# Token shift by DMA into a ring, and the loads of two stages in the order of their use

### Which function is being tuned?

```python
def shift_token(t):                                   # twice in each layer of the local transformer
    t1, t2 = jnp.split(t, 2, axis=-1)
    t2 = jnp.pad(t2, ((0, 0), (1, 0), (0, 0)))[:, :-1]
    return jnp.concatenate([t1, t2], axis=-1)

def _layer(x, wqkv, qs, ksc, wo, lg, lb, w1, b1, w2, b2):
    h = shift_token(x)
    q, k, v = jnp.split(h @ wqkv, 3, axis=-1)         # 8 heads of 64, l2norm and rotary on q and k
    o = local_attention(q, k, v)                      # windows of 64 with one look back
    x = x + o @ wo
    h = shift_token(x)
    h = (h - h.mean(-1)) / sqrt(h.var(-1) + 1e-05) * lg + lb
    a, g = jnp.split(h @ w1 + b1, 2, axis=-1)
    return x + (a * gelu(g)) @ w2 + b2

# third sublayer: a recurrence of 512 steps
c, z, r = jnp.split(layernorm(x) @ W.T + b, 3, axis=-1)
z, r = sigmoid(z), sigmoid(r)
def step(s, inp):
    c_t, z_t, r_t = inp
    s = z_t * s + (1.0 - z_t) * tanh(c_t + r_t * (u * s))
    return s, s

# fourth: scores = softmax(x @ Wg + bg); the two best of 8 experts
h = gelu(einsum('nd,edh->enh', x, W1) + b1)
eo = einsum('enh,ehd->end', h, W2) + b2
x = x + layernorm(weighted sum of the two chosen eo)
```

### Which lines change?

In the local transformer three DMA transfers per group of four tiles (from SBUF to SBUF) now write the shifted tokens into a ring of three groups, `shifted_in`. For attention, TensorE turns a tile of the ring with one transpose instead of three shifting matmuls; in the feed-forward part, VectorE reads the ring, and TensorE's three matmuls per group are gone. `hn` and `fT` share the memory of `raw`. The loads of that stage get semaphores of their own, in the order of use, and the waits for them move to the first user. In the last function the first block's loads come ahead of W1, its turning and projecting come ahead of W1's centring, ScalarE's copies of W1 stand at every second recurrence step from step 12 on, GpSimd's memset of `xg` stands at step 52, and VectorE's order for the first block interleaves its two halves.

```diff
@@ local_transformer, SyncE
+            def shift(k, src):
+                g = k % NG
+                if k >= RING:
+                    phase, last = (k - RING) // NG, (k - RING) % NG
+                    if phase % 2:
+                        sp.wait_ge(fcen, phase // 2 * NG + last + 1)
+                    else:
+                        sp.wait_ge(hT_ps, phase // 2 * NT + 4 * last + 4)
+                to, own, older = shifted_in[:, k % RING, :, :], 8 + 4 * g, 4 * g
+                sp.dma_start(to[0:1, :, 64:P], src[P - 1:P, older:older + 4, 64:P]).then_inc(moved[k % RING], 16)
+                sp.dma_start(to[1:P, :, 64:P], src[0:P - 1, own:own + 4, 64:P]).then_inc(moved[k % RING], 16)
+                sp.dma_start(to[:, :, 0:64], src[:, own:own + 4, 0:64]).then_inc(moved[k % RING], 16)
...
+                if l == 0:
+                    sp.dma_start(masks[:, :, :], c_masks.rearrange("p (i k) -> p i k", k=P)).then_inc(masks_in, 16)
+                sp.dma_start(wo[:, :, :], w_o[one, :, :].rearrange("a (c p) n -> p (a c) n", p=P)).then_inc(attn_w, 16)
+                for g in range(NG):
+                    if l:
+                        sp.wait_ge(y_sb, (l - 1) * NG + g + 1)
+                    shift(2 * l * NG + g, Y)
...
+                sp.wait_ge(zeroed, N_ZERO)
+                for g in range(NG):
+                    sp.wait_ge(a_sb, l * NT + 4 * g + 4)
+                    shift((2 * l + 1) * NG + g, A)
@@ local_transformer, TensorE
-                    pe.matmul(ps[0:64, T_H, 0:P], Y[:, n + 8, 0:64], ident[:, :], start=True, stop=True)
-                    pe.matmul(ps[64:128, T_H, 0:P], Y[:, n + 8, 64:128], shift[:, :], start=True, stop=False)
-                    pe.matmul(ps[64:128, T_H, 0:2], Y[:, n, 64:128], carry[:, 0:2], start=False, stop=True)\
-                        .then_inc(hT_ps, 1)
+                    k = 2 * l * NG + n // 4
+                    pe.wait_ge(moved[k % RING], 48 * (k // RING + 1))
+                    pe.transpose(ps[:, T_H, 0:P], shifted_in[:, k % RING, n % 4, :], ident[:, :]).then_inc(hT_ps, 1)
...
-                def f_shift(g):
...
-                pipeline(NG, [(f_shift, 0), (f_turn, 1), (f_down, 2), (f_up, 1)])
+                pipeline(NG, [(f_turn, 1), (f_down, 2), (f_up, 1)])
@@ local_transformer, VectorE
-                rows4 = ps[:, F_H, :].rearrange("p (t d) -> p t d", d=P)
...
-                    dve.wait_ge(fh_ps, m + 1)
+                    k = (2 * l + 1) * NG + g
+                    rows4 = shifted_in[:, k % RING, :, :]
+                    dve.wait_ge(moved[k % RING], 48 * (k // RING + 1))
@@ recurrence_and_experts, SyncE
-            sp.dma_start(last_m[:, :], c_last).then_inc(loaded, 16)
-            sp.dma_start(raw1[0][:, :, :], w1_in[0:E // 2].rearrange("e d h -> d e h")).then_inc(loaded1, 16)
-            sp.dma_start(raw1[1][:, :, :], w1_in[E // 2:E].rearrange("e d h -> d e h")).then_inc(loaded1, 16)
             sp.dma_start(ident[:, :], c_ident).then_inc(loaded, 16)
             sp.dma_start(w[:, :], w_in).then_inc(loaded, 16)
...
+            sp.dma_start(last_m[:, :], c_last).then_inc(loaded1, 16)
+            sp.dma_start(wg[:, :], wg_in).then_inc(loaded1, 16)
+            sp.dma_start(raw1[0][:, :, :], w1_in[0:E // 2].rearrange("e d h -> d e h")).then_inc(loaded1, 16)
+            sp.dma_start(raw1[1][:, :, :], w1_in[E // 2:E].rearrange("e d h -> d e h")).then_inc(loaded1, 16)
+            sp.dma_start(centre_m[:, :], c_centre).then_inc(loaded2, 16)
+            sp.dma_start(notyet[:, :], c_notyet).then_inc(loaded2, 16)
+            sp.dma_start(steps[:, :], c_steps.to_broadcast([P, N_STEPS])).then_inc(loaded2, 16)
@@ recurrence_and_experts, GpSimd (CLEAR_AT = 52)
-            pool.wait_ge(new1_ps, E)
-            pool.memset(xg[:, :, :], 0.0).then_inc(xg_zeroed, 1)
             for s in range(TICKS):
+                if s == CLEAR_AT:
+                    pool.wait_ge(new1_ps, E)
+                    pool.memset(xg[:, :, :], 0.0).then_inc(xg_zeroed, 1)
@@ recurrence_and_experts, TensorE
-            for e in range(E):
-                pe.wait_ge(loaded1, 32)
-                pe.matmul(ps[:, e, :], last_m[:, :], raw1[e // 4][:, e % 4, :], start=True, stop=True).then_inc(new1_ps, 1)
-            pe.wait_ge(new1_sb, E)
-            pe.matmul(ps[:, 7, 0:E], last_m[:, :], wg[:, :], start=True, stop=True).then_inc(wg_ps, 1)
-            pe.wait_ge(wg_sb, 1)
             for h in range(GB):
                 turn_x(0, h)
                 project_z(0, h)
                 project_r(0, h)
                 project_c(0, h)
+            pe.wait_ge(loaded1, 64)
+            pe.wait_ge(xT_sb, GB)
+            for e, read in zip(range(E), (xT_sb, xT_sb, z_sb, r_sb, c_sb, z_sb, r_sb, c_sb)):
+                pe.wait_ge(read, GB if e in (0, 1, 5, 6, 7) else 1)
+                pe.matmul(ps[:, e, :], last_m[:, :], raw1[e // 4][:, e % 4, :], start=True, stop=True).then_inc(new1_ps, 1)
+            pe.wait_ge(new1_sb, E)
...
@@ recurrence_and_experts, ScalarE (W1_AT = 12)
             y_square(0, 0)
-            for e in range(E):
+            def copy_w1(e):
                 act.wait_ge(new1_ps, e + 1)
                 act.copy(new1[:, e, :], ps[:, e, :]).then_inc(new1_sb, 1)
...
             x_square(0, 0)
             y_square(0, 1)
-            x_square(0, 1)
...
             for h in range(GB):
                 copy_x(0, h)
+                if h == 0:
+                    x_square(0, 1)
...
+                if s >= W1_AT and (s - W1_AT) % 2 == 0 and (s - W1_AT) // 2 < E:
+                    copy_w1((s - W1_AT) // 2)
+                if s == W1_AT + 2 * E + 4:
+                    copy_wg()
@@ recurrence_and_experts, VectorE
-            for h in range(GB):
-                for name in ("y_total", "y_centre", "x_total", "x_centre", "y_var", "y_scale", "x_add", "x_var", "x_scale"):
-                    EARLY[name](0, h, 0, 1)
+            for name in ("y_total", "y_centre", "x_total", "x_centre", "y_var", "y_scale", "x_add"):
+                EARLY[name](0, 0, 0, 1)
+            for name in ("y_total", "y_centre"):
+                EARLY[name](0, 1, 0, 1)
             dve.wait_ge(loaded, 16 * N_LOADS)
...
+            EARLY["x_var"](0, 0, 0, 1)
+            for name in ("x_total", "x_centre"):
+                EARLY[name](0, 1, 0, 1)
+            EARLY["x_scale"](0, 0, 0, 1)
+            for name in ("y_var", "y_scale", "x_add", "x_var", "x_scale"):
+                EARLY[name](0, 1, 0, 1)
```

More of the change, by code:

```diff
@@ L39 @@
 LAYERS = 2
+RING = 3
 HID = 341
@@ L485, in local_transformer @@
 def local_transformer(nc, ps, Y, A, w_qkv, q_scale, k_scale, w_o, ln_g, ln_b, w_1, b_1, w_2, b_2,
-                      c_ident, c_shift, c_carry, c_masks, c_rot):
+                      c_ident, c_masks, c_rot):
     with ExitStack() as ctx:
@@ L494, in sem @@
             return nc.alloc_semaphore("lt_" + name)
-        ident, shift, carry = sb("ident", [P, P]), sb("shift", [P, P]), sb("carry", [P, P])
+        ident = sb("ident", [P, P])
+        shifted_in = sb("shifted_in", [P, RING, 4, P])
         ident16 = sb("ident16", [P, P], BF16)
@@ L522, in local_transformer @@
         frs = sb("frs", [P, 4])
-        cen, hn = sb("cen", [P, 4, P]), sb("hn", [P, 4, P])
-        fT = sb("fT", [P, 4 * P])
+        cen = sb("cen", [P, 4, P])
+        hn, fT = raw[:, 0:4 * P].rearrange("p (t d) -> p t d", d=P), raw[:, 4 * P:8 * P]
         gate, hid = sb("gate", [P, 2, 4 * P]), sb("hid", [P, 3, 4 * P])
         ab2 = sb("ab2", [P, 4, P])
+        moved = [sem(f"moved{n}") for n in range(RING)]
         T_H, T_QK, T_V, T_S, T_O = 0, 1, 3, 4, 6
-        F_H, F_T, F_A, F_G, F_Y = 0, 1, 2, 4, 6
-        zeroed, const_in, const16 = sem("zeroed"), sem("const_in"), sem("const16")
+        F_T, F_A, F_G, F_Y = 1, 2, 4, 6
+        zeroed, turn_in, const_in, const16 = sem("zeroed"), sem("turn_in"), sem("const_in"), sem("const16")
+        qkv_in, scale_in, masks_in = sem("qkv_in"), sem("scale_in"), sem("masks_in")
         attn_w, ffn_w, rot_ready = sem("attn_w"), sem("ffn_w"), sem("rot_ready")
@@ L544, in local_transformer @@
         oT_ps, oT_sb, wo_ps, a_sb = sem("oT_ps"), sem("oT_sb"), sem("wo_ps"), sem("a_sb")
-        fh_ps, fmean, fscaled, fcen, fsqd, fvar, feps, frstd, fhn, fT_ps, fT_sb = (
-            sem("fh_ps"), sem("fmean"), sem("fscaled"), sem("fcen"), sem("fsqd"), sem("fvar"), sem("feps"),
+        fmean, fscaled, fcen, fsqd, fvar, feps, frstd, fhn, fT_ps, fT_sb = (
+            sem("fmean"), sem("fscaled"), sem("fcen"), sem("fsqd"), sem("fvar"), sem("feps"),
             sem("frstd"), sem("fhn"), sem("fT_ps"), sem("fT_sb"))
@@ L549, in local_transformer @@
                                                        sem("ab2_sb"), sem("y_sb"))
-        N_CONST, N_ATTN_W, N_FFN_W, N_ZERO = 5, 8, 13, 7
+        N_TURN, N_SCALE, N_FFN_W, N_ZERO = 1, 6, 13, 7
         block = ctx.enter_context(nc.Block())
@@ L555, in _ @@
         def _(sp):
[L556 to L559, removed]
```

(78 more changed lines are left out.)

### What did one profiled run look like?

One profiled execution on the slowest core, in us unless ns is written; L12 is line 12 of the kernel. 1 busy time (PEld: TensorE's weight loads), 2 busy tenths in 40 slices (PEclk: granted clock), 3 DMA queues, 4 the chain that ended last, 5 costly groups with the idle time before them and its releaser, 6 DMA issues. The chain is left out here.

```text
span 1689.5 us, 35542 instructions
## 1 busy us (share of the span) xinstructions
PE 1272.9 (75%) x11722; PEld 914.3 (54%) x11786; DVE 1115.5 (66%) x2688; ACT 969.4 (57%) x2343; POOL 725.7 (43%) x760
## 2 busy tenths in 40 slices
PE   5888875999999889799999988941121567768890
PEld 3666652666666655466666655520011356667780
DVE  3676654888888746588888865535787686684043
ACT  3666644788887623588788863324454556654340
POOL 4677665455454312445455432212011324441755
PEclk9899877999999989999999999976555688888995
DMA  2000002000000000000000000020110323425751
GB/s 60 2 2 2 2 2 63 2 2 2 1 2 2 1 29 1 15 2 2 2 2 2 1 2 1 1 69 26 57 50 5 100 75 118 132 89 158 221 165 54
DMA packets 58810, 64.30 MB, mean 38 GB/s; under 512 B 9886, under 2 KB 38664, under 8 KB 58632
## 3 DMA queue, kind: packets, MB, share of 16 engines
q1 hardware_dynamic: 54535, 53.63, 10.7%
q0 software_dynamic: 4096, 8.40, 1.6%
HBM read 46.10 MB, written 15.93 MB: 37 GB/s over the span
## 5 line engine op out<-in xcount | busy, mean ns | idle before, releaser
L610 POOL TENSOR_TENSOR lt_t_sin<-lt_raw,lt_rot 128x512 f32<-128x512 f32 x128 | 160.3, 1274 | 301.1 <-ACT lt_raw L822 288.9
L1686 ACT ACTIVATE re_add<-re_link 128x8 f32<-128x8 f32 x512 | 111.2, 217 | 170.0 <-DVE re_link L1872 163.2
L619 POOL TENSOR_TENSOR lt_t_cos<-lt_t_cos,lt_t_sin 128x1024 f32<-128x1024 f32 x64 | 151.6, 2368 | 9.2
L1872 DVE TENSOR_TENSOR_SCAN re_link<-re_mul,re_add 128x24 f32<-128x24 f32 x512 | 107.0, 209 | 72.4 <-ACT re_add L1686 40.5
L1487 PE MATMUL ps<-re_xgT,re_ring 128*128 128x128 f32 x736 | 112.2, 302 | 40.2 <-ACT re_xgT L1667 20.4
L850 ACT ACTIVATE lt_prob<-lt_prob 128x512 f32<-128x512 f32 x128 | 80.6, 629 | 100.4 <-DVE lt_prob L982 100.4
L670 PE MATMUL ps<-lt_wqkv,lt_hT 128*128 128x512 f32 x256 | 124.6, 610 | 6.1 <-ACT lt_hT L815 6.1
L1487 PEld LDWEIGHTS ps<-re_xgT,re_ring 128*128 128x128 f32 x736 | 99.9, 211 | 52.0 <-issue 51.7
L979 DVE TENSOR_REDUCE lt_mx<-ps 128x4 f32<-128x512 f32 x128 | 87.8, 686 | 40.5 <-PE ps L708 40.5
L1874 DVE TENSOR_TENSOR re_add<-re_link,re_z 128x8 f32<-128x8 f32 x512 | 95.9, 187 | 18.0 <-DVE re_link L1872 0.4
L1499 PE MATMUL ps<-Y,re_hid 128*128 x736 | 105.1, 291 | 1.3 <-ACT re_hid L1673 1.3
(11 more groups left out here) (278 smaller groups left out, 3448.8 us busy)
## 6 DMA issues: line engine op xcount, KB each, us to landing
re_ring<-re_pack_hbm SPq DMA_DIRECT2D x92, 256.0 KB, 3.1
re_res_hbm<-re_res SPq DMA_DIRECT2D x20, 256.0 KB, 3.4
re_pack_hbm<-re_late SPq DMA_DIRECT2D x1, 2032.0 KB
X<-L_attn_x_dram SPq DMA_DIRECT2D x3, 512.0 KB, 4.0
lt_wqkv<-L_ffn_wqkv_dram SPq DMA_DIRECT2D x2, 768.0 KB, 4.8
out_dram<-X SPq DMA_DIRECT2D x3, 512.0 KB, 3.8
re_xg_hbm<-re_xg SPq DMA_DIRECT2D x1, 1472.0 KB, 13.2
re_ring<-L_ffn_W_dram SPq DMA_DIRECT2D x1, 1024.0 KB, 5.5
```

Source lines behind the costliest of these rows:

```text
L610: pool.tensor_tensor(t[:, :, :, to], u[:, :, :, frm], r[:, :, to].unsqueeze(2).to_broadcast([P, 2, LH, half]), ALU.mult)\
L619: pool.tensor_tensor(t, t, t_sin[:, :], ALU.add).then_inc(roped, 1)
L1686: act.activation(add[:, i % 2, t + 1, :, H_], link[:, i % 2, t, :, A_], ACT.Tanh).then_inc(h_sb, 1)
L1872: dve.tensor_tensor_scan(row[0], row[1], row[2], 0.0, ALU.mult, ALU.add).then_inc(linked, 1)
```

### How fast was the old version?

| | |
|---|---|
| time, median of 3 (lowest to highest) | 1695.49 us (1687.71 to 1702.38) |
| profiled execution: time, span | 1692.0 us, 1689.5 us |
| busy PE, PEld | 1272.9 us (75%), 914.3 us (54%) |
| busy DVE, ACT, POOL | 1115.5 us (66%), 969.4 us (57%), 725.7 us (43%) |
| mean granted TensorE clock | 0.879 |

### What did the forecast say?

The prediction took attention as bound by its cycle through TensorE and ScalarE's copies, and later work by the recurrence steps: 1695.5 - 19 (head) - 4 (first groups) + 1 (start), about 1673 us, 1659 to 1687 at 8 in 10.

### Faster or slower?

The kernel now needs 1.1% less time.

The changed kernel took 1676.88 us (median of 6, 1675.32 to 1684.29), the kernel before 1695.26 us beside it: a ratio of 0.9888, with a 95% interval of 0.9858 to 0.9919. That is 18.4 us less where 22 were forecast (1673 us, 1659 to 1687).

| stretch, us | before | changed | changed, second profile |
|---|---|---|---|
| window attention, not changed | 255.9 | 259.3 | 256.1 |
| local transformer's start to its first matmul | 11.9 | 17.8 | 17.9 |
| first matmul to the last function's start | 842.1 | 851.3 | 844.5 |
| last function's start to the first recurrence step | 51.6 | 26.2 | 26.1 |
| first step to the end | 528.0 | 527.9 | 531.0 |

What follows compares the result with a forecast made beforehand.

Steps and rivals of the forecast that it cites:

- The head brings the steps forward by 24 us: Last function's head: about 16 us off the wait before X's square, some 8 more by interleaving halves and moving the memset.
- 5 us come back between the steps: Recurrence: eight W1 copies, some 0.3 us each beyond ScalarE's slack, and the memset at step 52 cost 5 us; 19 remain.
- The shift in attention is not on the path: Attention tiles: TensorE already waits 0.44 us a tile for ScalarE's qT copy; time taken from the shift only lengthens that wait.
- The start of the local transformer loses 1 us: Stage start: the first transpose waits behind a similar number of transfers, then the ring; 0 to 3 us lost, 1 taken.
- The feed-forward part gains nothing per group, and 4 us by the first group of each layer: Shift matmuls end before hn is ready, so no gain per group; each layer's first group gains some 2 us, twice.
- The way to a slower kernel: Late ring transfers stall TensorE some 2 us in 16 attention groups, W1's storing delays experts: about 1710 us; over 1% slower 0.04.
- it was to bring 3 us: Local transformer: the ring was to gain 4 us at the layers' first groups and lose 1 us at the start.

Runs made afterwards that it cites:

- second profile: Nothing changed against the changed kernel, run once more beside the follow-up kernels; the profiled execution took 1677.38 us, the median of 4 runs 1678.34 us.
- second pair of kernels: Changed kernel with the first group's ring transfers started by ScalarE, 1681.01 us, against the same with three unread matmuls per feed-forward group put back, 1676.60 us.

### Why the kernel became faster, by less than the head of the last function gave

The main cause of the measured outcome is that the first block of tokens no longer waits for the experts' W1. Before, the last function loaded W1, centred it on TensorE and copied it on ScalarE ahead of the first tokens, and the first of 512 recurrence steps came 51.6 us after the function's start. After, it comes at 26.2 us. With only W1 moved (and GpSimd's memset with it) and VectorE's order kept it came at 33.8 us, so this move gives 17.8 us, and interleaving the two halves of the first block the other 7.6. With this head alone, and the shift left to its matrices, the kernel took 1664.0 us against 1695.6 before; the changed kernel took 1676.9, as the ring costs time.

Point by point, what was forecast:

- *The head brings the steps forward by 24 us.* It was 25.4 us, and by the forecast's way: ScalarE's square of X follows X at once, where it had stood behind eight copies.
- *5 us come back between the steps, by the copies of W1 and the memset, and the rest reaches the end.* First step to end took 528.0 us before and 527.9 and 531.0 in two profiles after: 0 to 3 us came back.
- *The shift in attention is not on the path.* Right. TensorE's wait for ScalarE's copy of qT grew from 0.44 to 0.73 us a tile, and the tile went from 9.63 to 9.60 us, 2 us over both layers. A busy share of 96% on TensorE there (285 to 580 us, before) meant little: its work shrank and the tile's time hardly did.
- *The start of the local transformer loses 1 us.* Mis-sized: its first matmul came 17.8 us after the stage's start, not 11.9, so 6 us were lost. I had counted the number of transfers and not what one costs. Of a group's three transfers, the one of 127 rows that shifts by a row moves at 17 GB/s and keeps to 0.08 of the sixteen DMA engines, about one of them; the one of 128 rows behind it moves at 141 GB/s. Starting the first group's transfers from another queue did not help: the first matmul came at 23.2 us, as the second group's 127 rows then moved at the same time, and the two together got 18 GB/s. A store of W1 in 127 rows, without a shift and in pieces of 2 KB, also keeps to 0.07 of the engines, so the 127 rows are what the slow ones share; the shift in another number of rows was not run. The Trainium skill, DMA: Bandwidth & Descriptors, section Specifications, asks for pieces of at least 512 bytes for full rate. That bears on the ring's 127 and 128 rows alike, as both move in pieces of 256 bytes, and does not tell 17 GB/s from 141; no run here changed the piece size alone. Later groups are moved while TensorE has other work.
- *The feed-forward part gains nothing per group, and 4 us by the first group of each layer.* The 4 us were there and were lost again. VectorE took up a layer's first group 0.21 us after the last residual of attention, where it had stood 3.4 and 2.0 us behind. But TensorE, with the shift gone, idled 5.70 us ahead of that group's transpose, the granted clock was 0.50 for 13 us (the lower of its two levels, 1.2 and 2.4 GHz), and 12 matmuls took 8.14 us for 5.50. The step that failed is that work hidden in a wait costs nothing to take out. It cost in later groups too: TensorE idled 1.80 us ahead of each transpose where it had idled 0.52, and in two or three groups of a profile the clock fell and 24 matmuls that take 2.94 us took 4.57. With three matmuls put back at that place, their results read by nobody, the first group was 2.4 us shorter in each layer, the clock of five later groups was 1.00 for 0.97, and the kernel took 1671.0 us for 1678.3; in a second pair of kernels the same edit gave 4.4 us. The Trainium skill, TensorE: Matmul & The Clock Gate, section HAM oscillation — how this bites in real kernels, describes a TensorE that waits between bursts and starts the next with its clock halved. The trace agrees at the first group, with a clock of 0.50 through the wait of 5.70 us and the matmuls behind it; behind the shorter wait of 1.80 us the matmuls were slow in 9 groups of 46, all profiles taken together.
- *The way to a slower kernel, by late ring transfers and W1's late storing.* It did not come. No tile of attention waited for the ring. The store of W1 now holds SyncE's queue until 93 us after the first step, where it was 43 us in the kernel before, but from the first step to the end no more than 3 us were lost by all causes together.

So the sum came out near the forecast partly by luck, by two errors that partly cancel: less came back between the steps than allowed for, and the ring cost time where it was to bring 3 us. Against the kernel that has the new head and no ring, the changed kernel is some 13 us slower by the medians. The 6 us at the start are in both its profiles. Putting the matmuls back gave 4 to 7 us, and by the profiles the low clock costs 8 in the feed-forward part; the ring gives back some 4 at the first groups and 2 over the tiles. What is left, some 5 us, is at the ends of attention: from the residual of the fourth-last tile to that of the last pass 28.0 and 28.5 us in the changed kernel's second profile, and 25.7 in both layers without the ring. But the kernel before has 28.4 us there too in one layer, and 25.7 in the other, so it is not settled how much of it is the ring's.

### What carries over to other kernels?

Look for the load or the preparation that stands ahead of the first step of a serial chain without being needed by it, and move it into the chain's idle slots; here that brought the first step forward by 17.8 us. Before taking hidden matmuls off TensorE, see what fills the wait afterwards, as the work behind a longer idle stretch can run at half the clock. Price a DMA transfer by the share of the DMA engines that it gets and not by its bytes alone, above all the one that nothing can hide, at the start of a stage; a copy of 127 rows got about one engine of sixteen here.

### What did the runs show of the hardware that I had not expected?

More matmuls made the kernel faster: three matmuls per group that nobody reads, 1.46 us of TensorE, gave 7.3 and 4.4 us in two pairs of kernels. And a DMA transfer of 127 rows kept to 0.07 or 0.08 of the sixteen DMA engines, in pieces of 256 bytes (17 GB/s) as of 2 KB (26 GB/s), where one of 128 rows in pieces of 256 bytes moved at 141 GB/s. It holds its queue: the transfer behind it stood there for 6.43 us, and whatever follows starts later; with such a transfer in each of two queues both were held for 15 to 16 us.
